# Eleven one-hot lookups in a DLRM tower, with ids compared to row numbers in PSUM

## The edit

Eleven tables are picked and sixteen gathered, so that a tile has four quads of four gathers. The one-hot chunks of VectorE are made by two tensor-tensor comparisons for each pick, whose second operand, the row numbers, lies in PSUM (`psN`); ScalarE makes two chunks for every pick. The transposes during the picks come after the picks that `DUE` lists, and the ring has ten buffers. `ET` has the four samples of a group innermost and no padding; a group's product has 104 rows and 108 columns, and is copied whole into `gram`, one bank by each engine. The pairs are written by four DMAs, each from every fourth partition (32 partitions), and read back in six pieces; for the last tile GpSimd issues part of the reads. The order of the steps behind the picks changes. The core of the diff:

```diff
-    Q = 32
...
-    W = (J - TAIL) // 2
 
     DN = dense_rows.shape[0]
-    BLOCK_ROWS = [W * W, W * W, W * W, J * TAIL]
-    ROWS = BLOCK_ROWS[:3] + [BLOCK_ROWS[3] + DN]
-    NC = len(ROWS)
+    NB = F // WIDTH
+    NC = len(CHUNKS)
+    PAIR_ROWS = [sum(WIDTH * (end - first) for b, first, end in chunk) for chunk in CHUNKS]
+    ROWS = PAIR_ROWS[:NC - 1] + [PAIR_ROWS[NC - 1] + DN]
     N1 = w2.shape[0] // P
     N2 = w2.shape[1] // P
     ORDER = [0, 2, 1, 3]
@@ -49,11 +48,12 @@
     CH = [t.shape[0] // V for t in picked_tables]
     CM = max(CH)
     WARM_UP = 10
-    BY_ACT = [1 if CH[k] == min(CH) or k % 2 else 2 for k in range(FP)]
+    BY_ACT = [2] * FP
+    HOT_SPLIT = 3
     TABLES = 3
-    RING = 8
-    LAG = 1
-    DURING_PICKS = FP - LAG
+    RING = 10
+    DUE = [2, 3, 4, 6, 7, 8, 9, 10]
+    DURING_PICKS = len(DUE)
...
-        ET = sb("ET", [P, T, G, S, Q])
-        gram = sb("gram", [P, 2, J, G])
+        ET = sb("ET", [P, T, G, F, S])
+        gram = sb("gram", [P, 2, S, F, G])
...
+        psN = psH[:, 1, 0, 0:2 * CM].rearrange("p (x c) -> p x c", x=2)
+
+        blocks = nc.dram_tensor("pair_blocks", (T, NB, S, P // S, WIDTH * G), fp32, kind="Internal").ap()
...
+        def write_blocks(eng, t, s):
+
+            src = gram[s:P:S, t % 2, s, :, :].rearrange("i (b j) g -> i b (j g)", b=NB)
+            eng.dma_start(blocks[t, :, s, :, :].rearrange("b i x -> i b x"), src).then_inc(blocks_out[t], 16)
+
+        def read_pairs(eng, t, c):
+
+            r = 0
+            for b, first, end in CHUNKS[c]:
+                n = WIDTH * (end - first)
+                src = blocks[t, b, :, first:end, :].rearrange("s i (j g) -> (i j) s g", g=G)
+                eng.dma_start(zT[r:r + n, t, c, :].rearrange("r (s g) -> r s g", s=S), src).then_inc(chunk_in[t][c], 16)
+                r += n
+
...
         def quad_views(n):
 
             fs = QUADS[n % NQ]
-            return (ET[:, n // NQ, :, :, fs[0]:fs[-1] + 1],
-                    psT[:, n % 2, 0:len(fs), :].rearrange("d f (s g) -> d g s f", s=S))
-
-        def unit_views(m, s, banks):
+            return (ET[:, n // NQ, :, fs[0]:fs[-1] + 1, :],
+                    psT[:, n % 2, 0:len(fs), :].rearrange("d f (s g) -> d g f s", s=S))
+
+        def unit_views(m, bank):
 
             t, u = divmod(m, U)
-            src = psG[Q * s:Q * s + J, m % 2, banks, 0:GB * S * J].rearrange(
-                "i b (g c) -> i b g c", c=S * J)[:, :, :, J * s:J * (s + 1)]
-            dst = gram[Q * s:Q * s + J, t % 2, :, GU * u:GU * (u + 1)].rearrange("i j (b g) -> i b g j", g=GB)
-            return dst[:, banks], src
-
-
-        UNIT_BANKS = [[slice(0, 2)]] * (T * U - 1) + [[slice(0, 1), slice(1, 2)]]
+            g = GU * u + GB * bank
+            return (gram[0:S * J, t % 2, :, :, g:g + GB].rearrange("p s j g -> p g j s"),
+                    psG[0:S * J, m % 2, bank, 0:GB * S * F].rearrange("p (g j s) -> p g j s", j=F, s=S))
...
-        steps = interleaved(units(0), quads(DURING_PICKS, 2 * NQ)) + quads(2 * NQ, 2 * NQ + 2)
-        steps += interleaved(units(1), quads(2 * NQ + 2, 3 * NQ))
-        steps += mlp(0) + quads(3 * NQ, 3 * NQ + 1) + units(2) + [("layer3", 0)]
-        steps += quads(3 * NQ + 1, 3 * NQ + 2) + mlp(1) + quads(3 * NQ + 2, 4 * NQ) + [("layer3", 1)] + units(3)
-        steps += mlp(2) + [("chunk", 0), ("chunk", 1), ("layer3", T - 2), ("chunk", 2), ("chunk", 3),
-                           ("relu1", T - 1), ("layer2", T - 1), ("layer3", T - 1)]
+        steps = units(0) + quads(8, 9) + units(1) + quads(9, 11) + mlp(0) + quads(11, 12) + units(2)
+        steps += quads(12, 13) + [("layer3", 0)] + quads(13, 14) + mlp(1) + quads(14, 16) + [("layer3", 1)] + units(3)
+        steps += mlp(2) + [("chunk", 0), ("layer3", T - 2), ("chunk", 1), ("chunk", 2),
+("chunk", 3), ("relu1", T - 1), ("layer2", T - 1), ("layer3", T - 1)]
...
-                for b in range(2):
-                    sp.dma_start(blocks[t, b], gram[:, t % 2, W * b:W * (b + 1), :].rearrange("p j g -> p (j g)")
-                                 ).then_inc(blocks_out[t][b], 16)
-                sp.dma_start(tail[t], gram[:, t % 2, 2 * W:J, :].rearrange("p j g -> p (j g)")
-                             ).then_inc(tail_out[t], 16)
-                sp.wait_ge(blocks_out[t][0], 16)
-                read_rows(t, 0, blocks[t, 0], 0, W, W)
-                sp.wait_ge(blocks_out[t][1], 16)
-                read_rows(t, 1, blocks[t, 1], 0, W, W)
-                read_rows(t, 2, blocks[t, 1], W, W, W)
-                sp.wait_ge(tail_out[t], 16)
-                read_rows(t, 3, tail[t], 0, J, TAIL)
+                for x in range(S):
+                    write_blocks(sp, t, x)
+                sp.wait_ge(blocks_out[t], 16 * S)
+                for c in range(NC) if t < T - 1 else (0, 2):
+                    read_pairs(sp, t, c)
...
+            pool.wait_ge(row_int_ready, 2)
+            pool.memset(gram[96:P, 1, :, :, :], 0.0).then_inc(gram1_zero, 1)
+            pool.wait_ge(gram1_zero, 1)
...
+            pool.wait_ge(blocks_out[T - 1], 16 * S)
+            read_pairs(pool, T - 1, 3)
+            read_pairs(pool, T - 1, 1)
...
-                                pe.wait_ge(hot_ready, sum(CH[:k]) - sum(BY_ACT[:k]) + c + 1)
+                                pe.wait_ge(hot_ready, 2 * k + (1 if c < HOT_SPLIT else 2))
...
-                if m >= 2:
-                    pe.wait_ge(gram_dve, m - 1)
-                    pe.wait_ge(gram_act, m - 1)
                 for x in range(GU):
-                    group = ET[:, t, GU * u + x, :, :]
-                    stationary = group.rearrange("d s f -> d (s f)")[:, 0:Q * (S - 1) + J]
-                    o = psG[0:Q * (S - 1) + J, m % 2, x // GB, S * J * (x % GB):S * J * (x % GB + 1)]
-                    last = pe.matmul(o, stationary, group[:, :, 1:F], start=True, stop=True)
-                    if x + 1 in [GB * banks.stop for banks in UNIT_BANKS[m]]:
+                    if x % GB == 0 and m >= 2:
+                        pe.wait_ge(gram_dve if x == 0 else gram_act, m - 1)
+                    group = ET[:, t, GU * u + x, :, :].rearrange("d f s -> d (f s)")
+                    o = psG[0:S * J, m % 2, x // GB, S * F * (x % GB):S * F * (x % GB + 1)]
+                    last = pe.matmul(o, group[:, 0:S * J], group, start=True, stop=True)
+                    if (x + 1) % GB == 0:
                         last.then_inc(multiplied, 1)
...
             for x in range(FP):
                 pick(x)
-                if x >= LAG:
-                    transposes(x - LAG)
-            pe.wait_ge(pad_zero, T)
+                for n in range(DURING_PICKS):
+                    if DUE[n] == x:
+                        transposes(n)
...
-                for c in range(CH[k] - BY_ACT[k]):
-                    dve.tensor_scalar(hot[:, k % 2, c, :], pick_ids[:, k % TABLES, :], row_number(k, c), None, ALU.is_equal
-                                      ).then_inc(hot_ready, 1)
+                own = CH[k] - BY_ACT[k]
+                for first, end in ((0, HOT_SPLIT), (HOT_SPLIT, own)):
+                    shape = [V, end - first, B]
+                    numbers = psN[:, int(CH[k] != min(CH)), first:end]
+                    dve.tensor_tensor(hot[:, k % 2, first:end, :], pick_ids[:, k % TABLES, :].unsqueeze(1).to_broadcast(shape),
+                                      numbers.unsqueeze(2).to_broadcast(shape), ALU.is_equal).then_inc(hot_ready, 1)
...
-                for x, banks in enumerate(UNIT_BANKS[m]):
-                    dve.wait_ge(multiplied, m + x + 1)
-                    dve.tensor_copy(*unit_views(m, 0, banks))
-                    last = dve.tensor_copy(*unit_views(m, 1, banks))
-                last.then_inc(gram_dve, 1)
+                    dve.wait_ge(blocks_out[m // U - 2], 16 * S)
+                dve.wait_ge(multiplied, 2 * m + 1)
+                dve.tensor_copy(*unit_views(m, 0)).then_inc(gram_dve, 1)
...
-            def zero_pads(t):
-
-                act.wait_ge(gram_zero, 1)
-                act.copy(ET[:, t, :, :, F:Q].rearrange("d g s f -> d (g s) f"),
-                         gram[:, 0, 0:S * (Q - F), :].rearrange("d f g -> d (f g)").rearrange(
-                             "d (x f) -> d x f", f=Q - F)).then_inc(pad_zero, 1)
...
+                act.copy(*unit_views(m, 1)).then_inc(gram_act, 1)
...
+            act.copy(psN, row_int[:, :, :]).then_inc(row_no_ready, 1)
...
-PICKED = 10
-TAIL = 4
+PICKED = 11
+WIDTH = 9
+CHUNKS = [[(2, 0, 14)], [(1, 0, 14)], [(0, 0, 8), (1, 14, 17)], [(2, 14, 26)]]
...
```

More of the change, by code:

```diff
@@ L87, in dlrm_tower @@
         h2 = sb("h2", [P, N2, P])
-        y_sb = sb("y_sb", [1, B])
+        y_sb = table[0:1, 0, 0:B // D, :].rearrange("o a d -> o (a d)")
         psT = pb("psT", [P, 2, 4, P])
@@ L106, in dlrm_tower @@
         psP = psG[:, :, 0, :]
-        blocks = nc.dram_tensor("pair_blocks", (T, 2, P, W * G), fp32, kind="Internal").ap()
-        tail = nc.dram_tensor("pair_tail", (T, P, TAIL * G), fp32, kind="Internal").ap()
```

(74 more changed lines are left out.)

## The computation

```python
# ids (512, 27); tbl_0 has 125000 rows, eight have 12500, twelve 1250, six 1000; all fp32
e = jnp.stack([tbl_f[ids[:, f]] for f in range(27)], axis=1)        # (512, 27, 128)
interactions = jnp.einsum('bnd,bmd->bnm', e, e)
i, j = jnp.triu_indices(27, k=1)
z = interactions[:, i, j]                                           # (512, 351)
h = jnp.concatenate([z, dense_ctx], axis=1)                         # (512, 367)
h = jnp.maximum(h @ W_top1 + b_top1, 0.0)                           # (512, 512)
h = jnp.maximum(h @ W_top2 + b_top2, 0.0)                           # (512, 256)
y = h @ W_top3                                                      # (512, 1)
```

## Baseline

| Quantity | Value |
|---|---|
| Time, median of 3 runs | 133.42 us (131.99 to 136.03) |
| Profiled execution: its time, its span | 131.83 us, 130.0 us |
| TensorE matmul, weight load | 110.6 us (85%), 97.2 us (75%) |
| VectorE, ScalarE, GpSimd | 70.5 us (54%), 67.0 us (52%), 79.3 us (61%) |
| Gathers, L276, 68 of them | mean 1153 ns, from 940 to 2682 ns |
| One-hot chunk on ScalarE, L508 and L512, 12 each | 728 ns and 630 ns |
| Copy of a pick, L489, 10 of them | 1089 ns |
| Products of one tile in the chain, L326 | 7.03 us |
| Copies of products, L437 and L438, 26 x 208 | about 510 ns |
| Chain that ended last, by engine | PE 58%, POOL 21%, DMA 10%, issue 6% |

### Its profile

The page is one execution under the profiler, slowest core; times in us unless marked ns, Lnnn a source line. Parts: engine busy times, 40 slices in busy tenths (PEclk is TensorE's granted clock), DMA queues, the critical chain, the costliest instruction groups (busy, mean ns, idle before and its releaser), DMA issues.

```text
span 130.0 us, 1993 instructions
## 1 busy us (share of the span) xinstructions
PE 110.6 (85%) x728; PEld 97.2 (75%) x728; DVE 70.5 (54%) x145; ACT 67.0 (52%) x109; POOL 79.3 (61%) x76
## 2 busy tenths in 40 slices
PE   5889993968049999999799583699998998999993
PEld 5867882846047888888699483699996987999891
DVE  4399999596904599990036543341257213671140
ACT  4095997879219669964436541441255031671021
POOL 2288888878878798988777787777877710000000
PEclk9999999999856999999999999999999999999999
DMA  2988676857562599411122473227512740006200
GB/s 60 331 346 237 245 192 243 246 155 273 130 244 61 105 324 368 128 45 40 40 61 54 124 167 67 61 52 206 109 45 61 206 80 5 0 0 167 42 0 1
DMA packets 15779, 17.28 MB, mean 133 GB/s; under 512 B 9881, under 2 KB 11993, under 8 KB 15642
## 3 DMA queue, kind: packets, MB, share of 16 engines
q1 hardware_dynamic: 13450, 12.44, 32.2%
q0 software_dynamic: 2176, 4.46, 12.7%
q10 hardware_dynamic: 144, 0.26, 0.8%
HBM read 15.45 MB, written 1.71 MB: 132 GB/s over the span
## 4 chain that ended last, share of the span: by engine, by line
PE 58%; POOL 21%; DMA 10%; issue 6%; ACT 2%; DVE 1%; DVEq 0%
POOL rows L276 21%; PE psG L309 18%; PE psG L326 17%; PE psH L340 8%; DMA rows<-in_tbl,ids_sb 7%; PE psH L370 6%; PE psT L289 4%; DMA ids_sb<-in_ids 4%; PE psG L352 3%; PE psH L383 1%; ACT ET L489 1%; ACT ET L485 0%; DVE y_sb L459 0%; DVE gram L438 0%; DVE gram L437 0%
## 5 line engine op out<-in xcount | busy, mean ns | idle before, releaser
L276 POOL DMA_INDIRECT rows<-in_tbl,ids_sb x68 | 78.4, 1153 | 24.3 <-issue 20.1
L309 PE MATMUL psG<-hot,parts 128*128 128x512 f32 x176 | 45.5, 417 | 1.0 <-ACT parts L498 1.0
L309 PEld LDWEIGHTS psG<-hot,parts 128*128 128x128 f32 x176 | 34.7, 202 | 8.7 <-ACT parts L498 1.3
L422 DVE TENSOR_SCALAR hot<-pick_ids,row_no 128x512 fp32r<-128x512 int32 x76 | 31.2, 479 | 5.0 <-DMA pick_ids<-in_picked_ids 2.6
L326 PE MATMUL psG<-ET 128*122 128x104 f32 x256 | 28.3, 269 | 0.8 <-ACT ET L489 0.8
L326 PEld LDWEIGHTS psG<-ET 128*122 128x122 f32 x256 | 27.8, 187 | 1.2 <-issue 1.2
L289 PE MATMUL psT<-ident,rows 128*128 128x128 f32 x68 | 11.2, 287 | 13.6 <-DMA rows<-in_tbl,ids_sb 13.3
L437 DVE COPY gram<-psG 26x208 f32<-26x208 f32 (+1 forms) x17 | 8.2, 485 | 23.2 <-PE psG L326 23.2
L289 PEld LDWEIGHTS psT<-ident,rows 128*128 128x128 f32 x68 | 8.1, 145 | 16.6 <-DMA rows<-in_tbl,ids_sb 15.1
L427 DVE TENSOR_TENSOR parts<-table,parts 128x1024 fp32r<-128x1024 f32 (+1 forms) x10 | 13.2, 1324 | 7.5 <-ACT parts L501 7.4
L529 ACT COPY gram<-psG 26x208 f32<-26x208 f32 (+1 forms) x17 | 8.3, 489 | 17.1 <-PE psG L326 17.1
(11 more groups left out here) (27 smaller groups left out, 46.1 us busy)
## 6 DMA issues: line engine op xcount, KB each, us to landing
table<-in_tbl SPq DMA_DIRECT2D x6, 512.0 KB, 5.2
table<-in_tbl SPq DMA_DIRECT2D x4, 640.0 KB, 6.2
pick_ids<-in_picked_ids SPq DMA_DIRECT2D x9, 256.0 KB, 4.8
pair_blocks<-gram SPq DMA_DIRECT2D x8, 176.0 KB, 1.9
rows<-in_tbl,ids_sb POOLq DMA_INDIRECT x68, 2.9
w_sb<-in_w SPq DMA_DIRECT2D x1, 1024.0 KB, 9.3
zT<-pair_blocks SPq DMA_DIRECT2D x12, 60.5 KB
w_sb<-in_w SPq DMA_DIRECT2D x1, 512.0 KB
```

What stands on the lines that cost most here:

```text
L276: pool.indirect_dma_start(out=rows[:, n % RING, x, :], out_offset=None, in_=gathered_tables[f], in_offset=bass.IndirectOffsetOnAxis(ap=ids ...
L309: last = pe.matmul(psP[:, k % 2, :], parts[:, k % 2, x, c, :], hot[:, k % 2, c, :], start=x == 0 and c == 0, stop=x == 1 and c == CH[k] - 1)
L422: dve.tensor_scalar(hot[:, k % 2, c, :], pick_ids[:, k % TABLES, :], row_number(k, c), None, ALU.is_equal).then_inc(hot_ready, 1)
```

## On the chip

The kernel now needs 2.9% less time.

| Quantity | Before | After |
|---|---|---|
| Time, median of 10 runs | 135.7 us (131.99 to 139.79) | 129.34 us (127.59 to 132.3) |
| Ratio of the two | | 0.971, 95% interval 0.963 to 0.980 |
| Profiled execution: time, span | 131.83, 130.0 us | 129.38, 127.8 us |
| End of the last pick | 63.3 us | 64.05 us |
| From there to the end; TensorE busy in it | 66.7 us; 58.0 | 63.75 us; 55.5 |

The account below looks back on a forecast made before the run. VectorE was taken to bound the pick stage, ending near 66.5 us; TensorE's remaining 59 us gave 125.5. Adding 1.5 for pairs, perhaps minus 1, made a span about 126, plus 1.8: 128 us, range 121.5 to 133.5.

Parts of the forecast that it names:

- The later transposes: Pick stage: first transposes due after pick 2, the fourth quad's after pick 6, remove TensorE's idle and slow clock, about 7 us.
- VectorE becomes the limit of the picks: Pick stage: VectorE takes 4.7 us for eight chunks, 6.0 for ten, above TensorE's 3.65 and 4.6; end near 66.5.
- The rate read from the splits: VectorE's new tensor-tensor comparisons: 1.03 ns an element plus about 0.16 us, so six chunks 3.5 us, eight 4.5.
- The slower way out: Comparisons reading PSUM run at 1.3 ns an element, adding about 10 us, time near 138; within 2% 0.18, slower 0.10.
- The gathers, four fewer, are by then well ahead: Behind the picks: idle in the stretch 71.5 to 84 (12.5 us, TensorE busy 7.5) goes, and small waits after it.
- TensorE's remaining work with hand-overs: Behind the picks: four times 7.0 us products, three towers of 5.7, transposes 3.6, 8.5 for the end, 1.5 hand-over: 59.
- 1.5 us more for the last tile's pairs: Last tile: four write issues with one common wait, and two reads through GpSimd, add 1.5 us.
- may give back 1: Products behind the picks: the narrower stationary operand and single copies may give back 1 us.

Follow-up runs that it names:

- the last two variants: Kernel before with later transposes alone, 134.07 us; the same plus comparisons against PSUM and two chunks of each pick on ScalarE, 123.93 us; kernel before beside them 131.63 us.
- the variant with nearly no waits: Kernel before with later transposes, comparisons against row numbers in PSUM and two chunks of each pick on ScalarE, still ten lookups: 123.93 us, ratio 0.948.

## Looking back

### Why the prediction was right, and where its sum was lucky

The forecast was 128 us, 121.5 to 133.5, faster; the kernel took 129.34 us, 2.9% less than before.

**The main cause of the measured time.** TensorE no longer waits for gathers: those waits were 13.3 us before, 8.3 in the picks and 5.0 behind them, and none are left. Most of that was paid out again. Between the two profiles TensorE's idle time fell by only 4.2 us (19.4 to 15.2), mainly since 4.2 us of waits for one-hot chunks and 4.7 for pairs came in their place. Its busy time rose by 2.0 us: the picks, with twenty more matmuls, take 51.1 instead of 45.5 us, and the narrower products give back 3.8 (24.5 instead of 28.3). What is left is 2.2 us of span.

**What took the gather waits away.** No single edit did, and what each is worth depends on the others. The new comparisons read the row numbers from PSUM, and a gather beside them takes 0.94 us; beside the old ones alone it mostly took 1.28 us. In the kernel before, with ten lookups and 68 gathers, this is worth much: with its transposes moved later and nothing else it took 134.1 us with 15.0 us of gather waits, with the PSUM comparisons added (and two chunks of each pick on ScalarE) 123.9 us with 1.0 us of waits. That the chunks moved to ScalarE have no part in those 10 us was not tried by itself. In the changed kernel, with eleven lookups and 64 gathers, it is worth little: with the old comparisons put back 4.5 us of gather waits returned, all in the picks, and the time rose from 129.9 to 131.3 us, or from 127.2 to 129.1 at a mean granted clock of 1.00. VectorE's 5.8 us for a pick of ten chunks then costs nearly what the gathers had cost. But the same comparisons with the row numbers in SBUF are a loss: they raised the time to 137.2 us and brought back 13.9 us of gather waits.

**The narrower products** are as large as the whole net gain at an equal clock. With 122 stationary columns instead of 104 and nothing else changed, a tile's products took 7.04 us instead of 6.15, and the time was 130.1 us at a clock of 1.00, where the changed kernel took 127.2 to 127.6 and the kernel before 129.6 (the three were measured on different chips).

**Where the rest went.** The kernel before with only later transposes and the PSUM comparisons took 123.9 us, 3 to 4 us less than the complete change at an equal clock. With ten lookups instead of eleven the changed kernel took 126.5 us, about 3 us less: the eleventh pick costs 5.8 us of VectorE, and the four gathers that it saves are 5 us of GpSimd, which, put back, cost one wait of 3.8 us. With the tower of tile 0 moved behind the products of tile 2 it took 125.2 us, 4.7 us less by the medians: a wait of 3.2 us for the pairs is gone, and layer 1 behind it takes 3.59 instead of 5.38 us. The two are not independent, and were not run together.

Point by point:

- *The later transposes take away the idle before the gather of the pick stage and most of the slow clock, about 7 us.* Alone, they let the picks end 4.9 us earlier (58.4 instead of 63.3 us), and gained nothing in the end, 134.1 against 131.6 us (ratio 1.022, 0.999 to 1.046), as the waits behind the picks grew from 5.0 to 10.2 us. The forecast did not carry this term into its total, since it took the stage's end from VectorE.
- *VectorE becomes the limit of the picks, 4.7 and 6.0 us each, end near 66.5.* Right: 4.5 and 5.8 us a pick, last pick at 64.05 us. The rate read from the splits, 1.03 ns an element, held with an operand in PSUM (1.04). The slower way out, 1.3 ns, did not come.
- *The gathers, four fewer, are by then well ahead, and the idle behind the picks goes.* It went, and the longer pick stage with fewer gathers has its part in it: with the old, slower comparisons put back there was still no gather wait behind the picks, and with ten lookups and 68 gathers, which also ends the picks 5.6 us earlier, one of 3.8 us came back. What the argument left out is where the new comparisons read from. With the row numbers in SBUF it would have promised the same gain, and the kernel took 137.2 us, with 10.6 us of gather waits in the picks and 3.3 behind them; that they stand in PSUM was priced at nothing. The hint was in the gathers of the kernel before: 940 ns at least, 1153 on average, and 1.1 to 2.0 us each from 5.6 to 23.6 us, when VectorE made chunks and splits without a pause.
- *TensorE's remaining work with hand-overs, 59 us, 1.5 us more for the last tile's pairs, 1 less for the products: 59.5.* It took 63.75 us. The last tile's wait was 1.5 us, as said. The wait for the pairs of tile 0, 3.2 us, was missing, as was the slower layer 1 behind it, 5.38 us where tile 1 took 3.75. In all, TensorE was idle for 8.2 us there, where 3 were forecast. The time came out near since this error of 4.25 us met the other one, a pick stage 2.45 us shorter than forecast. That is luck.
- *Narrower products, "may give back 1".* Too small: 4 x 0.88 = 3.5 us of TensorE. Without it the stage behind the picks would have missed its forecast by 2.5 us more.

### What to carry to other kernels

When GpSimd issues indirect DMAs beside a busy VectorE, compare each gather's duration with the shortest one. If it is longer, moving an operand of VectorE to PSUM may be worth more than a faster VectorE operation: 10 us here where gathers set the end, but under 2 us where VectorE was full as well. Count an engine's relief only while it still sets the end: a lookup that trades 5 us of GpSimd for 5.8 us of VectorE was a loss. When an early stage gets faster, look at what the order of steps now meets first: moving one tower behind one group of products gave 4.7 us. And put each edit back alone before naming the cause of a gain; here the edit that looked like the cause was worth 10 us in one kernel and under 2 in the other.

### What the runs showed that was not expected

- TensorE's time for an fp32 product grew with the width of the stationary operand: 64 instructions took 7.04 us with 122 columns and 6.15 us with 104, both with 108 moving columns. With 122 and 104 moving columns, in the kernel before, it was 7.03 us, so the moving operand made no difference there.
- Waits seem to cost twice. The seven runs of the kernel before beside the last two variants went from a span of 127.8 us at a mean granted clock of 1.00 to 135.6 us at 0.937, while the four runs of the variant with nearly no waits all had 1.00 and lay within 0.15 us. The spread goes with the time spent at the lower of the clock's two levels, 1.2 and 2.4 GHz; in the profile before the granted clock was 0.81 in the stretch in which TensorE idled for 5.3 us, and in the profile after 0.78 behind the wait of 3.2 us. So medians of the kernel before and after differ by more (6.4 us) than runs at a full clock (129.6 against 127.2 to 127.6 us), and a comparison of variants is best read at an equal clock.
- A gather's landing is not steady: 2.4 us at best, and 8.29 us in the pick stage with the old comparisons in the changed kernel, while the DMA engines moved 304 GB/s over that stretch. What held it there was not settled.
